# Zeroing the head buffers of a four-layer graph network: issued by SyncE inside the counting stage instead of by ScalarE in a stage of its own

## The chip, the cores and the metric

The kernel runs on one NeuronCore of one Trainium2 chip. The metric is the device time of one execution in microseconds (us). A NeuronCore has TensorE (PE in the profile, with PEld for its weight loads), VectorE (DVE), ScalarE (ACT), GpSimd (POOL) and SyncE (SP), each with a queue of its own, and 16 DMA engines that all of them share. A row with SPq or ACTq is something that the queue of that engine does without computing: here the issue of a DMA.

## The reference

12500 nodes with 64 features, 200000 edges (`src`, `dst`, sorted by `dst`), 32 features to an edge. Four residual layers, each on `relu(layernorm(x))`:

```python
edge_index = jnp.stack([src, dst])
h = jnp.maximum(_layernorm(x, axis=-1), 0.0)
x = x + _L0_gnn_ref(h, edge_index, ...)      # attention, 8 heads: softmax over the edges of one src
h = jnp.maximum(_layernorm(x, axis=-1), 0.0)
x = x + _L1_gnn_ref(h, src, dst, ...)        # edge MLP with gate, sum and max over the edges of one dst
h = jnp.maximum(_layernorm(x, axis=-1), 0.0)
x = x + _L2_gnn_ref(h, edge_index, edge_attr_32, ...)   # two transformer convolutions, softmax over dst
h = jnp.maximum(_layernorm(x, axis=-1), 0.0)
x = x + _L3_gnn_ref(h, edge_index, ...)      # normalised graph convolution
```

The change touches none of this arithmetic. It touches the filling of two buffers in device memory with zeros.

## The kernel before

The edges are padded to 200704 (`NE`), which is 1568 tiles (`ET`) of 128 (`P`); the nodes to 98 tiles (`NT`) of 128. Reductions over the edges of a node (a segment) work on tiles of 128 edges. An edge that begins a segment needs a row of its node's table, and the other edges of the segment need zeros in that place: the "heads" buffers hold these rows, one row to an edge. `C.heads8` is 200704 x 8 and `C.heads128` is 200704 x 128, both float32. They are filled with zeros once, early; later `project` scatters the node rows into them at the segments' starts (POOL rows `heads<-pj_res,pj_idx`), and the edge stages read them tile by tile.

The program is a row of stages. Each stage is an `nc.Block()` in which each engine that takes part has a list of instructions of its own; between two blocks all engines meet at a barrier. An engine that has nothing to do in a block waits at its end. Nothing but these blocks, the order of instructions in one engine's list, and semaphores inside a block sets the order of the work. The early stages are, in order of time:

- `constants` and `read_ids`: the ids are loaded, turned by TensorE, and split by VectorE into low and high digits (`lo_d`, `hi_d`, `lo_s`, `hi_s`).
- `zero_heads`: VectorE fills the tile `zeros` (128 x 4096 float32), then ScalarE's queue issues 53 DMAs from it: 4 of 128 x 3136 words into `heads8`, 49 of 128 x 4096 words into `heads128`. The block has no wait for their landing.
- `count_nodes`: a histogram of the ids. 196 groups of 8 tiles; for each, VectorE makes four one-hot tiles (`hist_low`, `hist_high`, L238) and TensorE does 16 matmuls with them (L292) into two PSUM banks. The one-hot tiles have two buffers. After the loop come short sums (`cnt_d`, `start_d` and so on).
- `node_bounds`: 32 short VectorE instructions, then SyncE stores six small index tables.
- `zeros_written`: a block in which SyncE waits until the 53 DMAs have landed.
- `tile_starts`, `load_nodes`, layer norm, `project`, `head_rows`, `sort_by_src` (all edges are sorted by source; names beginning with `rank_`), and then the four layers' edge stages.

The names in the rows: `heads<-zeros` is the filling, `hist_zero` the first small tile of the count, `hist_ps` its PSUM banks. "PEq L129" names as releaser the barrier of the block at line 129.

Of the kernel before, what the change touches and what calls it, by code (L numbers as in the profile page):

```python
# [12 lines left out]
P = 128  # L29
# [5 lines left out]
NE = ET * P  # L35
# [85 lines left out]
            gp.wait_ge(s.sem, 6)  # L121


def zero_heads(pr, zeros, buffers):


    nc = pr.nc
    made, done = pr.count("zeros_made"), pr.count("zeros_written")
    with nc.Block() as block:  # L129
        @block.vector  # L130
        def _(v):
            v.memset(zeros[:, :], 0.0).then_inc(made.sem, 1)

        @block.scalar
        def _(act):
            act.wait_ge(made.sem, made.at(1))
            for buf in buffers:

                w = buf.shape[1]
                q = -(-w * (NE // P) // zeros.shape[1])  # L140
                while (NE // P) % q:
                    q += 1
                flat = buf.rearrange("(q p r) w -> q p (r w)", p=P, q=q)
                for j in range(q):
                    act.dma_start(flat[j], zeros[:, 0:flat.shape[2]]).then_inc(done.sem, 16)
                    done.passed(16)
    made.passed(1)


def zeros_written(pr):  # L150
    done = pr.count("zeros_written")
    with pr.nc.Block() as block:
        @block.sync
        def _(sp):
            sp.wait_ge(done.sem, done.at(0))


def block_at(b):
# [76 lines left out]
def one_hot(v, iota8, out, digit, g):  # L235

    n = out.shape[1]
    return v.tensor_tensor(out[:, :, :], iota8[:, 0:n, :], digit[:, bass.ds(G * g, G)].unsqueeze(1).to_broadcast([P, n, G]),  # L238
                           ALU.is_equal)


def count_nodes(pr, C):


    nc = pr.nc
    with ExitStack() as ctx:
        low = [[pr.sb(f"hist_low{j}{k}", [P, P, G], BF16, ctx) for k in range(2)] for j in range(2)]
        high = [[pr.sb(f"hist_high{j}{k}", [P, NT, G], BF16, ctx) for k in range(2)] for j in range(2)]
        zero = pr.sb("hist_zero", [P, P], BF16, ctx)
        tot = pr.sb("hist_tot", [P, NT], F32, ctx)  # L250
        run = pr.sb("hist_run", [P, NT], F32, ctx)
        hist = [pr.ps(f"hist_ps{j}", [P, 512], ctx) for j in range(2)]
        pre = pr.ps("hist_pre", [P, 512], ctx)
        zr, onehot, used, summed, copied, dv = (pr.count(n) for n in (
            "hist_zero", "hist_onehot", "hist_used", "hist_summed", "hist_copied", "hist_dve"))
        digits = ((C.lo_d, C.hi_d), (C.lo_s, C.hi_s))
        with nc.Block() as block:
            @block.vector
            def _(v):
                v.memset(zero[:, :], 0.0).then_inc(zr.sem, 1)  # L260
                with v.Fori(0, NGRP // 2) as i:
                    for k in range(2):
                        g = 2 * i + k

                        v.wait_ge(used.sem, g + 1)
                        for j, (lo, hi) in enumerate(digits):
                            one_hot(v, C.iota8, low[j][k], lo, g)
                            ins = one_hot(v, C.iota8, high[j][k], hi, g)
                        ins.then_inc(onehot.sem, 1)
                ch = Chain(v, dv)  # L270
                v.wait_ge(summed.sem, 1)
                for j, (cnt, start) in enumerate(((C.cnt_d, C.start_d), (C.cnt_s, C.start_s))):
                    ch.link(v.tensor_copy(cnt[:, :], hist[j][:, 0:NT]))
                    v.sem_inc(copied.sem, 1)
                    v.wait_ge(summed.sem, j + 2)
                    ch.link(v.tensor_copy(tot[:, :], pre[:, NT:2 * NT]))
                    ch.link(v.tensor_tensor_scan(run[:, :], C.ones[:, 0:NT], tot[:, :], 0.0, ALU.mult, ALU.add))
                    ch.link(v.tensor_tensor(run[:, :], run[:, :], tot[:, :], ALU.subtract))
                    ch.link(v.tensor_tensor(start[:, :], pre[:, 0:NT], run[:, :], ALU.add))

            @block.tensor
            def _(pe):
                pe.wait_ge(zr.sem, 1)
                pe.sem_inc(used.sem, 2)
                for j in range(2):
                    pe.matmul(hist[j][:, 0:NT], zero[:, :], zero[:, 0:NT], start=True, stop=False, skip_group_check=True)
                with pe.Fori(0, NGRP // 2) as i:
                    for k in range(2):
                        pe.wait_ge(onehot.sem, 2 * i + (k + 1))
                        for j in range(2):  # L290
                            for t in range(G):
                                ins = pe.matmul(hist[j][:, 0:NT], low[j][k][:, :, t], high[j][k][:, :, t],  # L292
                                                start=False, stop=False, skip_group_check=True)
                        ins.then_inc(used.sem, 1)
                for j in range(2):
                    ins = pe.matmul(hist[j][:, 0:NT], zero[:, :], zero[:, 0:NT], start=False, stop=True, skip_group_check=True)
                ins.then_inc(summed.sem, 1)
                for j, cnt in enumerate((C.cnt_d, C.cnt_s)):
                    pe.wait_ge(dv.sem, 1 + 5 * j)
                    pe.matmul(pre[:, 0:NT], C.before[:, :], cnt[:, :], start=True, stop=True)  # L300
                    pe.matmul(pre[:, NT:2 * NT], C.ones[:, :], cnt[:, :], start=True, stop=True).then_inc(summed.sem, 1)
# [1673 lines left out]
def load_nodes(pr, C, A, x):  # L1975

    ld, sq = pr.count("x_loaded"), pr.count("deg_rooted")
    with pr.nc.Block() as block:
        @block.sync
        def _(sp):  # L1980
            sp.dma_start(x[:, :, :], A["x"].rearrange("(t p) d -> p t d", p=P)).then_inc(ld.sem, 16)
            sp.wait_ge(ld.sem, 16)

        @block.vector
        def _(v):
            v.tensor_scalar(C.deg_scale[:, :], C.cnt_d[:, :], 1.0, None, ALU.max).then_inc(sq.sem, 1)
            v.wait_ge(sq.sem, 2)
            v.reciprocal(C.deg_scale[:, :], C.deg_scale[:, :]).then_inc(sq.sem, 1)
            v.wait_ge(sq.sem, 3)
            v.tensor_tensor(C.deg_scale[:, :], C.deg_scale[:, :], C.has_d[:, :], ALU.mult)  # L1990

        @block.scalar
        def _(act):
            act.wait_ge(sq.sem, 1)
            act.activation(C.deg_scale[:, :], C.deg_scale[:, :], ACT.Sqrt).then_inc(sq.sem, 1)


def gnn(nc, A, out):
    with ExitStack() as ctx:
        pr = Program(nc, ctx)  # L2000
# [23 lines left out]
        with ExitStack() as early:  # L2024
            C.lo_s, C.hi_s, C.lo_d, C.hi_d = (pr.sb(n, [P, ET], BF16, early) for n in ("lo_s", "hi_s", "lo_d", "hi_d"))
            with ExitStack() as filling:
                zeros = pr.sb("zeros", [P, 4096], F32, filling)
                C.seg_sb = pr.sb("seg_sb", [P, ET], F32, filling)
                read_ids(pr, C)
                zero_heads(pr, zeros, (C.heads8, C.heads128))  # L2030
                count_nodes(pr, C)
                node_bounds(pr, C)
                zeros_written(pr)
            tile_starts(pr, C, 0)
            load_nodes(pr, C, A, x)

            layernorm_relu(pr, C, x, h)
            project(pr, C, h, [(A["L0_gnn_W"], 0)], [], [(T0, 0, 0, D + 8), (S0, 0, D + 8, 8)],
                    heads=[(C.heads128, 0, 2 * D, C.ix_dst[0]), (C.heads8, D + 8, 8, C.ix_src[0])],
                    scores=(A["L0_gnn_dst_attn"], A["L0_gnn_src_attn"]))  # L2040
            head_rows(pr, C, T0, D + 8, C.heads72, C.first_d)
            sort_by_src(pr, C)
# [35 lines left out]
        for layer in ("1", "2"):  # L2078
            w = {n: A["L2_gnn_" + n + layer] for n in ("Wq", "bq", "Wk", "bk", "Wv", "bv", "We", "Ws", "bs")}
# [22 lines left out]
        with nc.Block() as block:  # L2102
            @block.sync
            def _(sp):
                full = N_NODES // P
                sp.dma_start(out[0:full * P, :].rearrange("(t p) d -> p t d", p=P), x[:, 0:full, :]).then_inc(st.sem, 16)
                sp.dma_start(out[full * P:N_NODES, :], x[0:N_NODES - full * P, full, :]).then_inc(st.sem, 16)
                sp.wait_ge(st.sem, 32)
# [24 lines left out]
```

## Time and profile before

| what | value |
|---|---|
| median of 3 runs | 16203.16 us |
| lowest and highest run | 16186.22 and 16300.67 us |
| span of the profiled execution, first to last instruction | 16200.6 us |
| busiest engines over the span | PE 65%, POOL 63%, DVE 44%, ACT 14% |
| mean granted TensorE clock | 0.707 |
| bytes moved | 1489.57 MB |

The profile gives the span of one execution, and no separate time around it. The span lies 2.6 us under the median of the three runs, so a number read from it can be set against the median as it is. The three runs lie 17 us below to 98 us above their median.

### The profile page before, as it was taken

The page shows a single profiled execution, that of the slowest core. Times are in us where ns is not written, and L with a number is a line of the kernel's source. Part 1 is how long each engine was busy: PE and PEld are TensorE (multiplying, and loading weights), DVE is VectorE, ACT ScalarE, POOL GpSimd, SP SyncE. Part 2 cuts the span into 40 slices and gives each one's busy share as a digit, 9 for nine tenths or more (in the row PEclk, how much of TensorE's full clock was granted, in tenths as well). Part 3 has the DMA queues.
Part 4 walks back from the last instruction along what each step waited for, and adds up shares of the span by engine and source line. Part 5 has one row for each costly group of instructions (what it writes and reads, how often), then busy time and mean ns, then how long its engine had stood idle before and what let it go on. Part 6 is the DMA issues. An engine that isn't in the chain of part 4 may idle for free. (4 is left out here: it accounts for less than half of the span.)

```text
span 16200.6 us, 219405 instructions
## 1 busy us (share of the span) xinstructions
PE 10585.1 (65%) x68328; PEld 9007.6 (56%) x68328; DVE 7091.9 (44%) x11156; ACT 2239.7 (14%) x4844; POOL 10129.0 (63%) x11164
## 2 busy tenths in 40 slices
PE   3929999999566236666616788881788882455551
PEld 2817777777455236665614677771577771445451
DVE  3724444444577425656522455552355553211111
ACT  0001111111233111111101111110111110000000
POOL 0055555555566657777752777775777776477776
PEclk9997877777666558888855777775677775555555
DMA  6011111111455347777721555552555552222221
GB/s 282 0 39 42 43 41 41 42 40 42 80 101 101 64 108 192 189 191 190 189 66 40 110 117 121 119 116 46 109 119 119 118 117 53 41 54 53 54 53 38
DMA packets 3584742, 1489.57 MB, mean 92 GB/s; under 512 B 2831101, under 2 KB 3429634, under 8 KB 3577878
## 3 DMA queue, kind: packets, MB, share of 16 engines
q1 hardware_dynamic: 3241538, 823.94, 23.5%
q0 software_dynamic: 325568, 548.54, 14.4%
q10 hardware_dynamic: 17556, 116.14, 1.7%
q8 instruction: 36, 0.59, 0.0%
q14 instruction: 44, 0.36, 0.0%
HBM read 914.41 MB, written 573.34 MB: 92 GB/s over the span
## 5 line engine op out<-in xcount | busy, mean ns | idle before, releaser
L934 POOL DMA_INDIRECT t_rows<-KV,t_index x3136 | 3011.2, 960 | 981.9 <-issue 923.1
L365 POOL DMA_INDIRECT sorted_rows<-rank_row,rank_place x1568 | 1564.8, 998 | 1322.5 <-ACT rank_row L520 875.7
L934 POOL DMA_INDIRECT m_rows<-T,m_index x1568 | 1693.1, 1080 | 492.1 <-issue 455.7
L934 POOL DMA_INDIRECT g_rows<-HN,g_index x1568 | 1479.3, 943 | 631.1 <-issue 477.6
L756 POOL DMA_INDIRECT heads<-pj_res,pj_idx x490 | 484.3, 988 | 1508.9 <-issue 1070.0
L1677 PE MATMUL g_sum_ps<-g_rows,g_same 128*128 128x64 f32 x3136 | 719.3, 424 | 912.2 <-DMA g_rows<-HN,g_index 890.5
L1677 PEld LDWEIGHTS g_sum_ps<-g_rows,g_same 128*128 128x128 f32 x3136 | 683.6, 330 | 989.5 <-issue 989.5
L438 PE MATMUL rank_total<-rank_high,rank_low 128*128 128x294 bf16 (+3 forms) x2744 | 1165.9, 579 | 0.0
L1427 PE MATMUL t_head_ps<-t_heads,t_same 128*128 128x64 f32 x6272 | 1015.9, 330 | 0.0
L1451 PE MATMUL t_sum_ps<-t_vals,t_same 128*128 128x65 f32 x6272 | 1002.9, 327 | 2.6 <-DVE t_vals L1386 2.6
L1660 DVE TENSOR_TENSOR g_same<-g_row_ps,g_seg 128x1024 f32<-128x1024 f32 x196 | 240.0, 1225 | 1721.5 <-PE g_row_ps L1670 1721.5
L1451 PEld LDWEIGHTS t_sum_ps<-t_vals,t_same 128*128 128x128 f32 x6272 | 969.2, 243 | 2.8 <-DVE t_vals L1386 2.8
L1427 PEld LDWEIGHTS t_head_ps<-t_heads,t_same 128*128 128x128 f32 x6272 | 956.2, 241 | 9.6
L818 PE MATMUL pj_trp<-ident,pj_stage 128*64 128x128 f32 x490 | 118.7, 420 | 1155.1 <-DVE pj_stage L779 830.6
L1361 DVE TENSOR_TENSOR t_both<-t_rows,t_edge_ps 128x1024 f32<-128x1024 f32 x392 | 478.6, 1221 | 720.6 <-DMA t_rows<-KV,t_index 693.0
L1829 POOL DMA_INDIRECT n_own<-part,n_index x490 | 477.7, 975 | 439.0 <-DMA n_index<-ix_dst 227.4
L818 PEld LDWEIGHTS pj_trp<-ident,pj_stage 128*64 128x64 f32 x490 | 84.8, 179 | 1184.2 <-issue 1168.2
L1412 PE MATMUL t_edge_ps<-t_ew,t_attrT 128*128 128x256 f32 x1568 | 598.0, 518 | 197.8 <-ACT t_attrT L1459 197.8
L1599 PE MATMUL m_msgT_ps<-ident,m_msg 128*128 128x128 f32 x784 | 180.1, 371 | 822.7 <-DVE m_msg L1564 822.7
L438 PEld LDWEIGHTS rank_total<-rank_high,rank_low 128*128 128x128 bf16 x2744 | 376.7, 148 | 598.7 <-issue 593.3
L1348 DVE TENSOR_TENSOR t_same<-t_row_ps,t_seg 128x1024 f32<-128x1024 f32 x392 | 478.6, 1221 | 523.5 <-PE t_row_ps L1401 519.8
L1401 PE MATMUL t_row_ps<-ident,t_seg 128*128 128x128 f32 x3136 | 531.8, 326 | 108.9 <-DMA t_attr<-in_edge_attr 108.9
(310 smaller groups left out, 23921.4 us busy)
## 6 DMA issues: line engine op xcount, KB each, us to landing
part<-t_out SPq DMA_DIRECT2D x392, 264.0 KB, 5.1
heads<-zeros ACTq DMA_DIRECT2D x49, 2048.0 KB, 48.8
m_heads<-heads SPq DMA_DIRECT2D x196, 512.0 KB
part<-m_out SPq DMA_DIRECT2D x196, 512.0 KB, 5.6
t_heads<-heads SPq DMA_DIRECT2D x392, 256.0 KB
part<-a_out SPq DMA_DIRECT2D x196, 320.0 KB, 2.8
a_rows<-sorted_rows SPq DMA_DIRECT2D x196, 292.0 KB, 3.8
rank_heads<-heads SPq DMA_DIRECT2D x196, 288.0 KB
```

The lines of the kernel that those rows point to most:

```text
L365: gp.indirect_dma_start(C.sorted_rows, bass.IndirectOffsetOnAxis(ap=place[k][:, t:t + 1], axis=0), row[k][:, t, :], None).then_inc(scatter ...
L438: return pe.matmul(total[:, regions.start * NT:regions.stop * NT], low[k % 2][:, :, t], high[k % 2][:, :, t].unsqueeze(1).to_broadcast([P, ...
L756: gp.indirect_dma_start(buf, bass.IndirectOffsetOnAxis(ap=idx[k][:, j, t:t + 1], axis=0), res[k][:, t, c:c + wd], None, bounds_check=NE - ...
L934: gp.indirect_dma_start(self.rows[k][:, t, :], None, self.table, bass.IndirectOffsetOnAxis(ap=self.slot[index][k][:, t:t + 1], axis=0))\
L1348: v.tensor_tensor(same[k % 2][:, :, :], row_ps[:, :].rearrange("p (t e) -> p t e", t=G), seg_of(k).unsqueeze(2).to_broadcast([P, G, P]), A ...
L1361: ch.link(v.tensor_tensor(both[:, :, :, :], rows[:, :, :].rearrange("p t (j d) -> p t j d", j=2), edge_ps[:, :].rearrange("p (t d) -> p t ...
L1401: ins = pe.transpose(row_ps[:, t * P:(t + 1) * P], seg_of(k)[:, t:t + 1].to_broadcast([P, P]), C.ident[:, :])
L1412: ins = pe.matmul(edge_ps[:, q * 256:(q + 1) * 256], attrT[:, q, :], ew[:, :, :].rearrange("p q d -> p (q d)"), start=True, stop=True)
L1427: ins = pe.matmul(head_ps[:, t * HW:(t + 1) * HW], same[k % 2][:, t, :], slots["heads"][k][:, t, :], start=True, stop=True)
L1451: ins = pe.matmul(sum_ps[:, sum_at(t):sum_at(t) + W], same[k % 2][:, t, :], vals[:, t, :], start=True, stop=True)
L1677: ins = pe.matmul(sum_ps[:, t * D:(t + 1) * D], same[k][:, t, :], io.rows[k][:, t, :], start=True, stop=True)
L1829: gp.indirect_dma_start(rows[:, t, :], None, src, bass.IndirectOffsetOnAxis(ap=index[k][:, q, t:t + 1], axis=0)).then_inc(got[k].sem, 16)
```

## The change

`zero_heads` and `zeros_written`, two blocks, go. The tile `zeros` is now filled by VectorE as its second instruction inside the block of `count_nodes`, behind the filling of `hist_zero` and ahead of the loop over one-hot tiles. In the same block SyncE, which had nothing to do there, waits for the tile, issues the same 53 DMAs, and waits for all of them to land. Sizes, sources and destinations of the DMAs stay as they are.

```diff
...
-def zero_heads(pr, zeros, buffers):
...
-    with nc.Block() as block:
-        @block.vector
-        def _(v):
-            v.memset(zeros[:, :], 0.0).then_inc(made.sem, 1)
-
-        @block.scalar
-        def _(act):
-            act.wait_ge(made.sem, made.at(1))
-            for buf in buffers:
...
-                for j in range(q):
-                    act.dma_start(flat[j], zeros[:, 0:flat.shape[2]]).then_inc(done.sem, 16)
-                    done.passed(16)
-    made.passed(1)
-
-
-def zeros_written(pr):
-    done = pr.count("zeros_written")
-    with pr.nc.Block() as block:
-        @block.sync
-        def _(sp):
-            sp.wait_ge(done.sem, done.at(0))
+def zero_buffers(zeros, buffers):
+
+    for buf in buffers:
+        w = buf.shape[1]
+        q = -(-w * (NE // P) // zeros.shape[1])
+        while (NE // P) % q:
+            q += 1
+        flat = buf.rearrange("(q p r) w -> q p (r w)", p=P, q=q)
+        for j in range(q):
+            yield flat[j], zeros[:, 0:flat.shape[2]]
...
-def count_nodes(pr, C):
+def count_nodes(pr, C, zeros, buffers):
...
+        zeros_made, zeros_written = pr.count("zeros_made"), pr.count("zeros_written")
         digits = ((C.lo_d, C.hi_d), (C.lo_s, C.hi_s))
         with nc.Block() as block:
+            @block.sync
+            def _(sp):
+                sp.wait_ge(zeros_made.sem, 1)
+                n = 0
+                for rows, source in zero_buffers(zeros, buffers):
+                    sp.dma_start(rows, source).then_inc(zeros_written.sem, 16)
+                    n += 16
+                sp.wait_ge(zeros_written.sem, n)
+
             @block.vector
             def _(v):
                 v.memset(zero[:, :], 0.0).then_inc(zr.sem, 1)
+                v.memset(zeros[:, :], 0.0).then_inc(zeros_made.sem, 1)
                 with v.Fori(0, NGRP // 2) as i:
...
                 read_ids(pr, C)
-                zero_heads(pr, zeros, (C.heads8, C.heads128))
-                count_nodes(pr, C)
+                count_nodes(pr, C, zeros, (C.heads8, C.heads128))
                 node_bounds(pr, C)
-                zeros_written(pr)
```

The order of VectorE's instructions from the end of `read_ids` into the counting loop, before (each UNCONDITIONAL_BRANCH is the way into or out of a block):

```order
L213 CAST hi_s<-ids_digit 128x1568
L188 UNCONDITIONAL_BRANCH
L130 UNCONDITIONAL_BRANCH
L132 MEMSET zeros 128x4096
L129 UNCONDITIONAL_BRANCH
L258 UNCONDITIONAL_BRANCH
L260 MEMSET hist_zero 128x64
L261 UNCONDITIONAL_BRANCH
```

and the same place in the changed kernel:

```order
L175 CAST hi_s<-ids_digit 128x1568
L150 UNCONDITIONAL_BRANCH
L230 UNCONDITIONAL_BRANCH
L232 MEMSET hist_zero 128x64
L233 MEMSET zeros 128x4096
L234 UNCONDITIONAL_BRANCH
```

One block boundary is gone from between the two fills, and they have changed places.

SyncE's queue from the loading of the ids to the tables of `tile_starts`, before:

```order
L192 DMA ids_raw<-in_src 98x16x128
L188 UNCONDITIONAL_BRANCH
L583 UNCONDITIONAL_BRANCH
L588 DMA ix_dst<-nb_out 128x98 x3
L588 DMA ix_src<-nb_out 128x98 x3
L556 UNCONDITIONAL_BRANCH
L153 UNCONDITIONAL_BRANCH
L152 UNCONDITIONAL_BRANCH
L603 UNCONDITIONAL_BRANCH
L605 DMA ts_last<-dst_col 128x1568
```

and in the changed kernel:

```order
L154 DMA ids_raw<-in_src 98x16x128
L150 UNCONDITIONAL_BRANCH
L221 UNCONDITIONAL_BRANCH
L226 DMA heads<-zeros 128x3136 x4
L226 DMA heads<-zeros 128x4096 x49
L220 UNCONDITIONAL_BRANCH
L556 UNCONDITIONAL_BRANCH
L561 DMA ix_dst<-nb_out 128x98 x3
L561 DMA ix_src<-nb_out 128x98 x3
L529 UNCONDITIONAL_BRANCH
L576 UNCONDITIONAL_BRANCH
L578 DMA ts_last<-dst_col 128x1568
```

The 53 DMAs have come from ScalarE's queue into SyncE's, ahead of the index tables, and the block at L152 is gone.

## Rows read from the trace of the kernel before

**Rows 1.** The page: busy time, then TensorE's clock and DMA in 40 slices.
```profile
PE 10585.1 (65%) x68328; PEld 9007.6 (56%) x68328; DVE 7091.9 (44%) x11156; ACT 2239.7 (14%) x4844; POOL 10129.0 (63%) x11164
...
PEclk9997877777666558888855777775677775555555
DMA  6011111111455347777721555552555552222221
GB/s 282 0 39 42 43 41 41 42 40 42 80 101 101 64 108 192 189 191 190 189 66 40 110 117 121 119 116 46 109 119 119 118 117 53 41 54 53 54 53 38
```

**Rows 2.** Busy time by stage; columns: window, length, PE, PEld, DVE, ACT, POOL, clock, DMA, GB/s.
```profile
0.00:258.70 258.70, 5.49 (x32) 5.19 (x32) 24.46 (x18) 0.00 (x0) 3.15 (x10) 1.00 0.88 366
258.70:834.80 576.10, 570.45 (x3148) 458.21 (x3148) 443.38 (x795) 0.00 (x0) 0.00 (x0) 1.00 0.08 34
...
1225.00:4090.00 2865.00, 2865.00 (x19978) 2182.05 (x19977) 1234.15 (x1564) 543.18 (x979) 1556.05 (x1559) 0.77 0.16 41
```

**Rows 3.** Timeline of 0 to 275 us; start, duration, engine, line, operation, idle before.
```profile
44.03 3.47 DVE L132 MEMSET zeros<- 128x4096 f32 x1 [8.66 <-PEq L188]
47.54 210.69 ACTq L145 DMA_DIRECT2D heads<-zeros  x53
258.74 0.11 DVE L260 MEMSET hist_zero<- 128x64 uint32 x1 [211.23 <-PEq L129]
...
259.09 0.69 DVE L238 TENSOR_TENSOR hist_low<-iota,lo_d 128x1024 bf16<-128x1024 bf16 x1 [0.24 <-PEq L284]
```

**Rows 4.** The 53 filling DMAs (line 145): issue times and landing.
```profile
L145 ACTq DMA_DIRECT2D heads<-zeros x53: 338/4264/8737, 47.5 to 254.3; - x53
...
DMA to landing us min/median/max: 5.2/48.2/51.8
```

**Rows 5.** Waits of SyncE's queue between 40 and 860 us.
```profile
SPq L257 <- PEq L257: 576.6, 1, 576.6
SPq L129 <- PEq L129: 215.5, 1, 215.5
...
SPq L152 <- PEq L152: 0.2, 1, 0.2
```

**Rows 6.** Windows of the filling, and of two loads on SyncE's queue.
```profile
47.50:303.50 256.00, 42.43 (x235) 34.05 (x236) 34.98 (x65) 0.00 (x0) 0.00 (x0) 1.00 1.00 426
855.80:873.30 17.50, 0.00 (x0) 0.00 (x0) 1.27 (x4) 1.57 (x2) 0.00 (x0) 1.00 0.92 184
4.40:13.40 9.00, 0.00 (x0) 0.00 (x0) 0.00 (x0) 0.00 (x0) 0.00 (x0) 1.00 0.71 178
```

**Rows 7.** Equal windows of the counting loop, the first two beside the filling.
```profile
262.00:282.00 20.00, 20.00 (x112) 16.09 (x111) 14.99 (x27) 0.00 (x0) 0.00 (x0) 1.00 0.99 422
282.00:302.00 20.00, 20.00 (x113) 16.06 (x112) 15.73 (x28) 0.00 (x0) 0.00 (x0) 1.00 1.01 429
...
400.00:420.00 20.00, 20.00 (x113) 16.09 (x111) 15.46 (x29) 0.00 (x0) 0.00 (x0) 1.00 0.00 0
700.00:720.00 20.00, 20.00 (x112) 16.10 (x111) 15.46 (x29) 0.00 (x0) 0.00 (x0) 1.00 0.00 0
```

**Rows 8.** Timeline of the end of the count.
```profile
834.53 0.26 DVE L279 TENSOR_TENSOR start_s<-hist_pre,hist_run 128x98 f32<-128x98 f32 x1
835.34 0.21 DVE L562 TENSOR_SCALAR has_d<-cnt_d 128x98 f32<-128x98 f32 x1 [0.55 <-PEq L257]
```

**Rows 9.** DMA issues of the filling: count, KB each, us to landing.
```profile
heads<-zeros ACTq DMA_DIRECT2D x49, 2048.0 KB, 48.8
heads<-zeros ACTq DMA_DIRECT2D x4, 1568.0 KB, 10.3
```

**Rows 10.** Windows of the sorting stage, at a high and a low clock.
```profile
2400.00:2500.00 100.00, 100.00 (x756) 73.22 (x754) 47.53 (x60) 19.92 (x36) 60.15 (x61) 0.88 0.18 46
3600.00:3700.00 100.00, 100.00 (x634) 77.42 (x632) 39.08 (x49) 16.65 (x30) 49.99 (x51) 0.67 0.14 37
```

More of the change, by code:

```diff
@@ L121, in _ @@
             gp.wait_ge(s.sem, 6)
-def zero_heads(pr, zeros, buffers):
-    nc = pr.nc
-    made, done = pr.count("zeros_made"), pr.count("zeros_written")
-    with nc.Block() as block:
-        @block.vector
-        def _(v):
-            v.memset(zeros[:, :], 0.0).then_inc(made.sem, 1)
-        @block.scalar
-        def _(act):
-            act.wait_ge(made.sem, made.at(1))
-            for buf in buffers:
[L139 to L143, printed above, removed]
-                for j in range(q):
-                    act.dma_start(flat[j], zeros[:, 0:flat.shape[2]]).then_inc(done.sem, 16)
-                    done.passed(16)
-    made.passed(1)
-def zeros_written(pr):
-    done = pr.count("zeros_written")
-    with pr.nc.Block() as block:
-        @block.sync
-        def _(sp):
-            sp.wait_ge(done.sem, done.at(0))
+def zero_buffers(zeros, buffers):
[7 more added lines that the diff above has]
+            yield flat[j], zeros[:, 0:flat.shape[2]]
 def block_at(b):
```

## The prediction

> **What bounds the kernel now.** I read the page first. Over the span no engine is full: PE has 65%, POOL 63% [rows 1]. Stages with different limits follow each other, so those shares say nothing of what one early stage is worth. The slices of DMA say more: the first 405 us move 282 GB/s, a rate that no later slice reaches, and the next slice moves nothing [rows 1]. Something large is written at the very start, and only there.
>
> The windows by stage show who works meanwhile. From 0 to 258.7 us PE is busy for 5.49 us and DVE for 24.46, with 16 DMA engines at 0.88; from 258.7 to 834.8 us PE is busy for 570.45 of 576.10 us, with DMA at 0.08 [rows 2]. So there are two stages side by side in time, one that uses only DMA and one that uses hardly any.
>
> The timeline shows what holds the first of them. VectorE fills `zeros` in 3.47 us, ScalarE's queue then takes 210.69 us to issue 53 DMAs, and VectorE's next instruction comes after 211.23 us of idle time, released by the barrier of that block [rows 3]. The block doesn't wait for the data. What it waits for is the issuing itself: an issue takes 0.338 us at its shortest and 4.264 at the median, and a DMA lands up to 51.8 us after it was issued [rows 4]. The queue takes only so many DMAs ahead, and then it moves at the pace of the bytes. The last is issued at 254.3 us [rows 4], and the transfers end at about 303 us, inside the count [rows 6]. SyncE's waits give the same two stages from the side of an idle engine: 215.5 us for the filling's block, 576.6 us for the count's [rows 5].
>
> **The change, part by part.**
>
> *The filling's block goes.* Its barrier released the count at 258.74 us. The count's block now follows `read_ids` directly, so its first instruction, the `hist_zero` fill, stands where the `zeros` fill stood, at 44.03 us [rows 3]. That is 258.74 - 44.03 = 214.71 us earlier.
>
> *The fill of `zeros` stays on the path.* It is now ahead of the first one-hot tile on VectorE. Before, the first one-hot tile began 0.35 us after the start of `hist_zero` (259.09 - 258.74), of which 0.24 was a wait for TensorE's queue [rows 3]. Now 0.11 + 3.47 us of fills, with some 0.04 between instructions, stand there, and TensorE's word arrives under them. The first one-hot tile begins at 44.03 + 3.62 = 47.65 us, against 259.09: **211.4 us earlier**. Had `zeros` been filled elsewhere the gain would be 3.3 us more; it isn't. TensorE waits for the one-hot tiles and moves by the same amount.
>
> *The issuing moves to SyncE.* The queue of SyncE is empty in this block, before as after, so nothing stands behind the 53 issues except the index tables, which come a block later. With ScalarE's duration SyncE is busy issuing from 47.65 to about 258 us. The count's own work lasts from the first one-hot tile to the end of `start_s`, 259.09 to 834.79 us [rows 3, 8], that is 575.7 us, and now ends at 623.4 us. The issuing is hidden with 365 us to spare and costs nothing. Nobody on ScalarE waited for these issues either, except by the barrier.
>
> *The wait for the landing moves into the count.* The bytes are 49 x 2048 + 4 x 1568 KB = 106624 KB = 109.2 MB [rows 9], and at 426 GB/s [rows 6] they take 256 us: landed at about 304 us, 319 us before the count ends. No row shows SyncE's queue with DMAs of this shape. From below, it is as fast as ScalarE's, since each of these stores has the same 128 partitions by 16 KB. From above I take the slowest large transfers on SyncE's queue, the loads of the ids at 178 GB/s [rows 6]; these have shorter runs and the start of a transfer in their nine microseconds, so the bound is far. It gives 109.2 / 0.178 = 613 us, landed at 661, and so 38 us beyond the count. I take ScalarE's 426 GB/s, the row of the same transfer; the 38 us are kept for the range.
>
> *The loop beside the DMAs.* Before, some 42 us of the loop ran beside the filling, now 256 us. Four windows of 20 us hold 112, 113, 113 and 112 matmuls, the first two at 422 and 429 GB/s, the others at none [rows 7]. A cost of one matmul in 112 would be the most that such a count could hide: 0.9% of 256 us is 2 us either way. I take nothing.
>
> *The block `zeros_written` goes.* SyncE's own wait in it was 0.2 us [rows 5]; a barrier between two blocks costs VectorE 0.55 us from the end of one instruction to the start of the next [rows 8]. Between these I take **0.5 us**, as this one also held the branches into a block. It can't cost more, since the data had landed 540 us before.
>
> The sum is 211.4 + 0.5 = 211.9 us. Behind the count no instruction is added or reordered, and the scatters into the heads buffers still begin only after the wait. The span of 16200.6 us lies 2.6 us under the median, and I subtract from the median: 16203.2 - 211.9 = **15991.3 us**, 1.31% less.
>
> *A rule that speaks against it.* The median issue took 4.264 us and the shortest 0.338 [rows 4]. The Trainium skill (DMA: Bandwidth & Descriptors, Issuing engines are not separate DMA queues) says that DMAs of all issuing engines run on the same 16 DMA engines, and that spreading the issuing only saves "the time on the sequencer it takes to initiate the DMA, which is usually small relative to the DMA itself". By that rule alone the gain is the bare initiation, and by the row it is the whole held-up queue; the trace sides with the row, since the barrier at 258.74 us waited for the queue.
>
> **The rivals.**
>
> *A: the bytes are the price, whoever issues them.* All of the 109.2 MB must still be written, and if the loop slowed down by what the transfers take, only the bare issues would come off: 53 x 0.338 = 17.9 us, and 0.5 for the block, so 16184.8 us. This is the result that the page's rule would suggest. For it: DMA share is 1.00 through the filling [rows 6], so anything in the loop that needs a DMA would stand in line. Against it: the loop uses no DMA of its own, and the windows of the loop do not change [rows 7].
>
> *B: SyncE's queue is slow.* At 178 GB/s the count's block ends 38 us late: 16029 us, still 1.07% faster. To cancel the gain, the landing would have to come at 623 + 212 = 835 us, which is 109.2 MB in 787 us or 139 GB/s. Both of its loads are above that [rows 6].
>
> *C: the clock takes it back, and more.* The sorting stage is 2865 us in which PE is always busy, at a mean granted clock of 0.77 [rows 2], which changes from window to window: 756 matmuls in 100 us at 0.88, 634 at 0.67 [rows 10]. That is 122 matmuls for 0.21 of clock, 5.8 per hundredth. The stage does 19978 in 2865 us, 697 per 100 us. The change takes away 211 us in which PE rested, and if TensorE had to pay for that rest later, this is where. To lose 212 us the stage must take 3077 us, 649 per 100 us: 48 fewer, a mean clock of 0.69. That is the point from which the kernel becomes slower than before; at 0.67 over the whole stage, 634 per 100 us, it takes 3151 us, and the kernel 16277 us. Against it: the count already runs 576 us without rest at a clock of 1.00, and the 390 us between the count and the sort, in which PE does little, stay [rows 2]. Half such a drop, to 0.73, would give about 16090 us and count as no change.
>
> *D: the change doesn't do what it says.* Were the count held until the filling is done, the time would stay at about 16203 us. VectorE's queue holds no wait for the filling, and the two fills stand next to each other in the order above, so I hardly believe it.
>
> **How the numbers follow.** Forecast as above: 0.87. B as far as its bound: 0.03, faster still. C in part, between 16045 and 16203 us: 0.05. A: 0.02. D: 0.01. C in full, slower: 0.02. The likeliest case gives 15991 us. Its own range comes from the scatter of the three runs, 17 us below to 98 above the median: 15974 to 16089 us. For the range asked for I go down to 15960, which takes in the 2 us of the loop and a lucky clock in the sort, and up to 16100, which takes in B and half of C. One per cent of the median is 162 us, about what a measurement of this kernel can tell from no change; the forecast has 50 us more than that. Faster by over 1%: 0.88, the forecast and B less a little for scatter. Within 1%: 0.10. Slower: 0.02.
>
> **What would show it.** In the profile of the changed kernel the timeline should have the first one-hot tile at about 47.7 us, the last instruction of the count at 623 us, the 53 issues in SyncE's queue ending near 258 us, and the wait at the end of SyncE's block released by the other engines and not by a DMA. The loop should hold 112 or 113 matmuls in 20 us from the first window on. The sort should begin near 1013 us and again last about 2865 us at 0.77. A count that ends later than 623 us, released by `heads<-zeros`, is B; a loop that is slower until 304 us is A; a sort longer by 50 us or more at a lower clock is C. A gap in the program behind the sort, of which I have read only the totals, would make me wrong in a way that I haven't priced.

## The result, and the profile after

| | median | runs, lowest to highest |
|---|---|---|
| before | 16212.06 us | 4, 16186.22 to 16300.67 |
| changed | 15980.97 us | 4, 15959.39 to 16011.24 |

The ratio is 0.9848, with a 95% interval of 0.9821 to 0.9876; the two medians by themselves give 0.9857. The forecast was 15991.3 us, a ratio of 0.9869, and the kernel is faster by 1.5%. The profiled execution of the changed kernel has a span of 15957.6 us, 243 us less than before.

The page of the changed kernel, summary and slices:

```profile
span 15957.6 us, 219383 instructions
...
PE 10631.3 (67%) x68328; PEld 9047.9 (57%) x68328; DVE 7089.7 (44%) x11156; ACT 2240.0 (14%) x4844; POOL 10112.4 (63%) x11164
...
PEclk9987877786666568888755777775777775555555
DMA  6011111112555167777612555542555551222221
GB/s 286 22 38 41 42 42 42 41 42 42 101 102 102 39 161 192 191 194 191 171 33 61 118 119 118 118 101 62 109 118 118 119 118 42 45 53 53 53 53 38
```

Against [rows 1] the busy times are the same within half a per cent; only the span is shorter. No engine works less. What went is time in which none of the engines computed, and only DMAs ran.

The timeline of the changed kernel from the end of `read_ids`, and at the end of the count (start, duration, engine, line, operation, idle before it and what ended that):

```profile
43.33 0.11 DVE L232 MEMSET hist_zero<- 128x64 uint32 x1 [7.82 <-PEq L150]
...
44.25 3.47 DVE L233 MEMSET zeros<- 128x4096 f32 x1 [0.80 <-PEq L257]
47.63 0.63 DVE L200 TENSOR_TENSOR hist_low<-iota,lo_d 128x1024 bf16<-128x1024 bf16 x1
47.74 8.29 SPq L226 DMA_DIRECT2D heads<-zeros  x8
...
622.69 0.26 DVE L252 TENSOR_TENSOR start_s<-hist_pre,hist_run 128x98 f32<-128x98 f32 x1
623.80 0.21 DVE L535 TENSOR_SCALAR has_d<-cnt_d 128x98 f32<-128x98 f32 x1 [0.85 <-DVEq L220]
```

The first one-hot tile stood at 259.09 us [rows 3] and stands at 47.63: 211.46 us earlier, with 211.4 forecast. The end of `start_s` was at 834.79 [rows 8] and is at 622.95, 211.8 us earlier. The next block's first instruction now comes 0.85 us after it, where it was 0.55.

The 53 DMAs and the waits of SyncE's queue, in the same kernel:

```profile
L226 SPq DMA_DIRECT2D heads<-zeros x53: 375/4349/11995, 47.7 to 259.4; - x53
...
DMA to landing us min/median/max: 5.3/50.5/55.3
```

```profile
SPq L220 <- PEq L220: 311.5, 1, 311.5
SPq L220 <- DMA heads<-zeros: 47.9, 1, 47.9
```

Two waits stand at the end of SyncE's block, one after the other. For 47.9 us it waits for the last zeros to land, and then for 311.5 us for the other engines. The second number is the slack of the filling: so much longer could it have lasted. The last zeros land at 623.2 - 311.5 = 311.7 us. The windows show the same loop beside the DMAs and without them:

```profile
60.00:80.00 20.00, 20.00 (x113) 16.11 (x111) 15.46 (x29) 0.00 (x0) 0.00 (x0) 1.00 1.02 433
...
200.00:220.00 20.00, 20.00 (x112) 16.11 (x111) 15.48 (x29) 0.00 (x0) 0.00 (x0) 1.00 1.02 432
...
400.00:420.00 20.00, 20.00 (x112) 16.12 (x111) 15.73 (x28) 0.00 (x0) 0.00 (x0) 1.00 0.00 0
```

Behind the count the layer norm's first row begins at 661.9 us against 873.3, and the sorting's first load at 1010.0 against 1221.4: 211.4 us both times. So the change itself is worth 211.4 us in this trace. The profile's 243 us hold 31.6 us more, which arise later, in instructions that the change doesn't touch. The experiments take these up too.

### The profile page after: what moved, and what is told of

Its sections match the earlier page's. It is cut to its first block and busy times, and to the rows that moved or that the text cites. A ratio compares the mean times of both kernels' runs of the same rounds, so it can differ in the third digit from the quotient of the medians.

```text
span 15957.6 us, 219383 instructions
## 1 busy us (share of the span) xinstructions
PE 10631.3 (67%) x68328; PEld 9047.9 (57%) x68328; DVE 7089.7 (44%) x11156; ACT 2240.0 (14%) x4844; POOL 10112.4 (63%) x11164
```

## The experiments

Three questions: is it the overlap or the queue, do the bytes cost anything beside the count, and where do the further 31.6 us come from?

**Only the queue changed (e1_sp_own_stage).** The kernel before, with the filling in its own block, issued by SyncE:

```diff
-        @block.scalar
+        @block.sync
         def _(act):
             act.wait_ge(made.sem, made.at(1))
```

> The kernel before, with one word changed: the filling keeps a block of its own, but SyncE issues the 53 DMAs instead of ScalarE. My theory (the gain is the overlap with the count, the issuing engine is worth nothing): the filling's block again holds the count until about 259 us, the time is that of the kernel before, 16210 us within 0.3%, and the first one-hot tile starts at 259 us give or take 5. Rival (the gain comes from the change of queue): 15980 to 16000 us. Rival B (SyncE's queue is slow): the block gets longer, up to 660 us, and the time up to 16600 us.

Measured: 16215.59 us, median of 10 runs, beside 16221.59 for the kernel before on the same chip; ratio 0.999 (0.9967 to 1.0013). The timeline of this kernel:

```profile
47.56 212.61 SPq L145 DMA_DIRECT2D heads<-zeros  x53
260.66 0.11 DVE L260 MEMSET hist_zero<- 128x64 uint32 x1 [213.12 <-PEq L129]
```

SyncE needs 212.61 us for what took ScalarE 210.69 [rows 3], and the barrier holds the count for as long. In the timeline SyncE's queue takes 1.9 us more, and the timing leaves at most 0.33% for a gain by the queue. The rival that SyncE's queue is slow falls.

**Only the overlap changed (e2_act_in_count).** The changed kernel, with ScalarE issuing inside the count:

```diff
         with nc.Block() as block:
-            @block.sync
+            @block.scalar
             def _(sp):
                 sp.wait_ge(zeros_made.sem, 1)
```

> The changed kernel, but ScalarE issues the 53 DMAs inside the counting block, and waits there for their landing. My theory: 15980 us within 0.3%, first one-hot tile at 47.7 us, end of the count at 623 us. If the engine mattered, this would lie between the changed kernel and the one before.

Measured: 15991.93 us; ratio 0.9851 (0.9826 to 0.9876). The layer norm begins at 661.9 us, as in the changed kernel. Together with e1 this settles the question: in a block of its own the filling holds the count for some 211 us on either queue, and inside the count it holds nothing on either. The overlap brings the whole gain that the timing can see.

**Twice the bytes (e5_fill_two), three times (e6_fill_three).** The edit of the first; the second has `range(2)`:

```diff
-                count_nodes(pr, C, zeros, (C.heads8, C.heads128))
+                spare = [pr.dram(f"spare{j}", (NE, 2 * D)) for j in range(1)]
+                count_nodes(pr, C, zeros, (C.heads8, C.heads128, *spare))
```

> The changed kernel with 102 DMAs instead of 53: a spare buffer of the size of heads128, read by nobody, is filled with zeros as well (extra work, on purpose). 109.2 + 102.8 MB at 426 GB/s land at 47.7 + 256 + 241 = 545 us, 78 us before the count ends. My theory (bytes are free until the count ends): time and end of the count as in the changed kernel, 15980 us and 623 us, the loop at 112 to 113 matmuls in 20 us beside 497 us of filling. Rival A (bytes cost wherever they go): 241 us more of full DMA make the loop longer; even 1% of it would show as 2 to 3 us at the end of the count, a bare price for the bytes as 241 us more.

Measured: 15984.09 us beside 16206.36 before; ratio 0.9864 (0.9844 to 0.9885). Windows and SyncE's waits of this kernel:

```profile
300.00:320.00 20.00, 20.00 (x113) 16.03 (x112) 15.45 (x29) 0.00 (x0) 0.00 (x0) 0.50 1.02 430
500.00:520.00 20.00, 20.00 (x112) 16.06 (x111) 15.44 (x28) 0.00 (x0) 0.00 (x0) 0.50 1.01 427
```

```profile
SPq L220 <- PEq L220: 64.3, 1, 64.3
SPq L220 <- DMA spare<-zeros: 48.5, 1, 48.5
```

The slack has fallen from 311.5 to 64.3 us, and nothing else moved: the layer norm begins at 662.0 us, and from the first one-hot tile to the end of `start_s` the count takes 575.9 us. It took 575.3 in the first profile of the changed kernel and 575.9 in the second (e3), so the profiles of one and the same kernel differ by 0.6 us, and 102.8 MB more beside the count cost no more than that. This is the cleanest statement against the rival that the bytes have a price wherever they go.

> The same with two spare buffers, 151 DMAs, 314.8 MB (extra work, on purpose). They land at 47.7 + 256 + 482 = 786 us, 163 us after the count's own work. My theory, and rival B's threshold: the block now ends with a wait on heads<-zeros, node_bounds begins at about 787 us, and the time is 15980 + 163 = 16143 us. The rest is now behind the count and not ahead of it: if idle time ahead of the later stages costs more than its length (the timed difference of before and after, some 240 us, is above the 212 us of the timeline), this shows as more than 163 us, up to 190.

Measured: 16167.38 us, median of 12 runs; ratio 0.9985 (0.997 to 1.0001), so the whole gain but 0.15% is gone. The timeline of this kernel at the count's end, and SyncE's wait:

```profile
623.30 0.26 DVE L252 TENSOR_TENSOR start_s<-hist_pre,hist_run 128x98 f32<-128x98 f32 x1
...
800.36 0.21 DVE L535 TENSOR_SCALAR has_d<-cnt_d 128x98 f32<-128x98 f32 x1 [176.80 <-PEq L220]
```

```profile
SPq L220 <- DMA spare<-zeros: 49.6, 1, 49.6
```

The count's work ends at 623.6 us as ever, and then VectorE stands for 176.80 us. The wait for the other engines has shrunk to 0.2 us in SyncE's list; what holds the end of the block is the wait for the DMA. That is how the rival "the filling becomes the bound" looks in a profile. (My expectation named `heads<-zeros`; the last DMAs of this block are those of the spare.) The price is 176 us (layer norm at 837.9 against 661.9) and not the 163 that I had. The windows of this kernel's end of filling tell why:

```profile
47.70:784.00 736.30, 570.42 (x3146) 457.43 (x3146) 442.95 (x795) 0.00 (x0) 0.00 (x0) 0.50 1.01 426
...
788.00:792.00 4.00, 0.00 (x0) 0.00 (x0) 0.00 (x0) 0.00 (x0) 0.00 (x0) 0.50 0.06 25
...
796.00:800.00 4.00, 0.00 (x0) 0.00 (x0) 0.00 (x0) 0.00 (x0) 0.00 (x0) 0.50 0.05 20
```

Up to 784 us the rate is the forecast 426 GB/s. Then a share of 0.05 to 0.07, that of one of the 16 DMA engines, is still at work for some 13 us. The trace has its packets of 16 KB one right behind the other, 0.611 us each, and never two at once. This engine lags behind the others, and only its end ends the wait. The timed difference to e5_fill_two is 183 us against 176 in the timelines, so rest behind the count costs its length, within what these runs can tell. The profile is of the fastest of the 12 runs, 16101.95 us, and its span says little of the median.

**The slow transfer (e7_short_runs).** The same bytes in runs of 512 bytes:

```diff
+        if w == 2 * D:
+            flat = buf.rearrange("(q r p) w -> q p r w", p=P, q=q)
+            for j in range(q):
+                yield flat[j], zeros[:, 0:flat.shape[2] * w].rearrange("p (r w) -> p r w", w=w)
+            continue
         flat = buf.rearrange("(q p r) w -> q p (r w)", p=P, q=q)
```

> The changed kernel, with the same bytes written to heads128 in runs of 512 bytes instead of 16 KB (each of the 49 DMAs has 128 partitions with 32 rows of 512 bytes). This is the slow transfer of rival B. My theory: even at 178 GB/s, the rate of the ids' loads, it would land at 640 us and cost 17 us; at about 260 GB/s, which the edge MLP's slices reach at full share (190 / 0.73), it lands near 460 us and costs nothing: 15980 us within 20, and the wait of SyncE's block ends with the other engines. Rival B: lands after 640 us, and the time is up by as much as that is beyond 623.

Measured: 15985.08 us; ratio 0.9861 (0.9836 to 0.9885). Windows and waits of this kernel:

```profile
200.00:220.00 20.00, 20.00 (x113) 16.09 (x112) 15.72 (x28) 0.00 (x0) 0.00 (x0) 1.00 1.03 285
...
400.00:420.00 20.00, 20.00 (x113) 16.09 (x112) 15.72 (x28) 0.00 (x0) 0.00 (x0) 1.00 1.03 286
```

```profile
SPq L225 <- PEq L225: 199.4, 1, 199.4
...
SPq L225 <- DMA heads<-zeros: 10.0, 1, 10.0
```

The rate falls from 426 to some 286 GB/s, the landing comes at about 424 us, and 199.4 us of slack are left. The layer norm begins at 661.8 us. Rival B's bound, 178 GB/s, was too pessimistic for these bytes: runs of 512 bytes alone don't bring it about.

**The changed kernel again (e3_changed_again).**

> The changed kernel once more, to see whether the 31 us by which its profile is shorter than the shift of the count (243 against 211.5 us) are the change's own or the scatter of the later stages. Theory 'scatter': the shift at the end of the layer norm is again 211.4 us, and the sorting, the edge MLP and the other edge stages differ from the first profile of the changed kernel by several us each, either way; ratio 0.987 within 0.002. Theory 'own': sort 6 us and edge MLP 16 us shorter than in the kernel before once more, span 15958 us within 5.

Measured: 15977.15 us; ratio 0.9845 (0.9816 to 0.9873); span of the profile 15970.2. Neither theory is met as I wrote it. The layer norm began at 663.3 us and the sort at 1012.2, 210.0 and 209.2 us earlier than before and not 211.4, so the lead itself scatters by some 2 us. The sort took 26 us less than in the kernel before, where 'own' asked for 6 less, and the span is 12 us above the 15958 of 'own'. The edge MLP's stores lasted 2162 us here, 2143 in the first profile of the changed kernel and 2159 in that of before, so its 16 us were scatter. The ratio, 0.9845, lies outside 0.987 within 0.002, though. The sorting lies between its first load and the next stage's gather; in the first profile of the changed kernel, and in e6_fill_three, these rows are

```profile
L318 SPq DMA_DIRECT2D rank_src<-src_col x196: 332/333/587, 1010.0 to 3825.7; - x196
...
L602 POOL DMA_INDIRECT hr_rows<-S,first_s x16: 938/958/975, 3915.6 to 3934.4; - x16
```

```profile
L318 SPq DMA_DIRECT2D rank_src<-src_col x196: 332/333/600, 1185.4 to 3966.3; - x196
...
L602 POOL DMA_INDIRECT hr_rows<-S,first_s x16: 938/956/977, 4045.9 to 4064.8; - x16
```

and give 2905.6 and 2860.5 us for the same instructions. Over all nine profiles (e4 is described below; the clock is the mean granted one of the sort):

| kernel | sort, us | clock of the sort | span without the sort, us |
|---|---|---|---|
| before | 2912.2 | 0.77 | 13288.4 |
| e1, own stage | 2893.9 | 0.78 | 13283.5 |
| changed | 2905.6 | 0.77 | 13052.0 |
| e2, ScalarE in the count | 2915.3 | 0.77 | 13075.1 |
| e3, changed again | 2886.2 | 0.78 | 13084.0 |
| e4, x load too | 2911.8 | 0.77 | 13044.2 |
| e5, fill two | 2934.7 | 0.76 | 13071.0 |
| e7, short runs | 2930.4 | 0.76 | 13076.5 |
| e6, fill three | 2860.5 | 0.79 | 13239.7 |

The sort scatters over 74 us with no relation to the change: 2903 us on average in the two kernels with a stage of their own, 2914 in the five with the overlap and the same early stages (changed, e2, e3, e5, e7). What it goes with is the granted clock, as it can where TensorE is busy for 98.5% of the time. Each of the nine sorts has the same 19994 matmuls, and the order by length is the order by clock, from 2860.5 us at 0.79 to 2934.7 at 0.76. The prediction's price, 5.8 matmuls in 100 us for each hundredth of clock, comes to 17 fewer of 697, or some 73 us, for these three hundredths. Without the sort, the averages are 13286 and 13072 us, 214 apart, with 211.4 in the timeline. So the 31.6 us of the first pair of profiles are 6.6 in the sort, 16.4 in the edge MLP (2158.9 against 2142.5 us), and the rest in smaller pieces of the later stages, and other pairs have other signs: with the sort, the same averages are 203 us apart. The timed medians differ by 231 us in the result above, by 244 in e3 (16221.6 less 15977.2), by 224 between e1 and e2, and by 222 and 221 in e5 and e7 (16206.4 less 15984.1 and less 15985.1). All are above 211.4, by ten to thirty microseconds; the scatter of single runs is larger, and whether some ten of them belong to the change these runs can't tell. That stays open.

**Two more things under the count (e4_x_load_too).** GpSimd fills `zeros`, and SyncE loads `x` in the count's block, ahead of the filling:

```diff
+            @block.gpsimd
+            def _(gp):
+                gp.memset(zeros[:, :], 0.0).then_inc(zeros_made.sem, 1)
+
             @block.sync
             def _(sp):
+                sp.dma_start(x[:, :, :], x_in.rearrange("(t p) d -> p t d", p=P)).then_inc(x_loaded.sem, 16)
                 sp.wait_ge(zeros_made.sem, 1)
...
+                sp.wait_ge(x_loaded.sem, 16)
                 sp.wait_ge(zeros_written.sem, n)
...
-                v.memset(zeros[:, :], 0.0).then_inc(zeros_made.sem, 1)
...
-        @block.sync
-        def _(sp):
-            sp.dma_start(x[:, :, :], A["x"].rearrange("(t p) d -> p t d", p=P)).then_inc(ld.sem, 16)
-            sp.wait_ge(ld.sem, 16)
```

> The changed kernel, with two more things taken into the counting block: GpSimd fills the tile of zeros (3.47 us leave VectorE's path), and SyncE loads x there, ahead of the filling, instead of in the block of load_nodes, which took 17.4 us. Expected: first one-hot tile at 44.2 us, 3.4 us earlier; load_nodes about 2.5 us instead of 17.4; together 18 us off the changed kernel, 0.11%, which the timing can hardly tell but the timeline can: layer norm starts at about 643.6 us instead of 661.9. Rival: GpSimd's fill is slower than VectorE's or holds VectorE's one-hot tiles up, and part of the 3.4 us is given back.

Measured: 15966.68 us; ratio 0.9838 (0.9805 to 0.9872), which the timing can't tell from the changed kernel's. The timeline can:

```profile
43.16 3.52 POOL L224 MEMSET zeros<- 128x4096 f32 x1 [39.19 <-POOLq L150]
43.21 0.87 SPq L228 DMA_DIRECT2D x<-in_x  x1
...
43.59 0.69 DVE L200 TENSOR_TENSOR hist_low<-iota,lo_d 128x1024 bf16<-128x1024 bf16 x1 [0.24 <-PEq L263]
...
643.14 6.69 DVE L635 TENSOR_REDUCE ln_mean<-x 128x98 f32<-128x6272 f32 x1 [0.30 <-PEq L1957]
```

GpSimd fills in 3.52 us, as fast as VectorE, while VectorE makes its first tiles in the usual 0.69 us. The first one-hot tile comes 4.0 us earlier than in the changed kernel, where 3.4 were expected. The layer norm begins at 643.1 us, 18.8 earlier; 18.3 were expected. It is the same step once more, on a smaller wait. By the timeline it is the better version, by a tenth of a per cent that the timing doesn't show.

## Why the prediction was right

- *What bounds the early stage.* Right. The block was held by ScalarE's queue, which moves at the pace of the bytes, and not by ScalarE: e1 puts SyncE in its place and finds 212.61 us.
- *The term 211.4 us.* Measured 211.46. Inside it one piece was wrong and another covered it, which I had not foreseen. I had the `zeros` fill start right behind the `hist_zero` fill; it started 0.92 us after it, with 0.80 us of idle time in between. But `hist_zero` came at 43.33 us and not at 44.03. This isn't scatter. Where `hist_zero` is the first instruction behind `read_ids`, VectorE's idle time ahead of it is 7.82 to 7.84 us (seven profiles), where `zeros` is the first it is 8.66 (before and e1), and the 0.80 us between the two fills come back in all six profiles that have them in this order. Counted from the end of VectorE's last instruction in `read_ids`, the `zeros` fill starts after 8.66 us in one order and after 7.83 + 0.11 + 0.80 = 8.74 in the other, and `hist_zero` fitted in ahead of it. What `zeros` waits for in these 0.8 us no run shows. In e4, where it isn't VectorE's, the first tile is 4.0 us earlier and not 3.4.
- *The 0.5 us for `zeros_written`.* Found and lost again. The lead over the kernel before was 211.46 us at the loop's start, 211.84 at its end and 211.54 at the first instruction of `node_bounds`, since the barrier out of the count now takes 0.85 us where it took 0.55. Then comes the place of the block that went. The next load on SyncE's queue, before and after:

```profile
849.13 0.34 SPq L605 DMA_DIRECT2D ts_last<-dst_col  x1
```

```profile
636.90 0.34 SPq L578 DMA_DIRECT2D ts_last<-dst_col  x1
```

The lead is 212.2 us here, some 0.6 more, as forecast. But VectorE's first instruction on the loaded table comes 4.54 us after that issue before and 5.24 after, and the lead is 211.5 us again; at the layer norm it is 211.3. Two more kernels with the overlap have 5.41 (e3) and 4.64 us (e5), so this load scatters by as much as the term. The net of the term was nothing.
- *The landing at 304 us.* The rate was right (425 to 426 GB/s), the end was 311.7 us. I took it from the filling in a block of its own, which did end at 305 us, in the kernel before and in e1. Beside the count one DMA engine ends later (last section). Hidden here, it cost 13 us in e6.
- *The loop beside the DMAs, nothing.* Right, and for twice the bytes as well (e5).
- *Rival A* falls with e5, *rival B* with e1 and e7; what it would look like, with the wait on the DMA, e6 shows. *Rival D* is excluded by the first timeline.
- *Rival C, the sort's clock.* It was given 0.07. Half of its reasoning is borne out: the sort's length does follow its granted clock, at the price that I read from two windows. The other half is not. The mean clock of the sort is 0.76 to 0.79 in the seven profiles in which TensorE no longer rests for 211 us ahead of the count, and 0.77 and 0.78 in the two in which it does. The averages, 2914 and 2903 us, are 11 us apart, within the scatter. No loss of the size that the rival needs goes with the missing rest, and the timed gain is above the timeline's 211.4 us, not below.
- *The total.* 15991.3 forecast, 15980.97 measured, and the medians' difference is 231 us where 211.9 were forecast. The mechanism accounts for 211.4 of it; the other 20 us are those left open under e3, and that they made the time shorter and not longer is no merit of the forecast. The range, 15960 to 16100 us, rested on the scatter of three runs. The median lies in it; of the eight timed runs of the changed kernel, 15951.70 to 16011.24, two lie below it, 15951.70 and 15959.39.

## What to carry to other kernels

A stage that only issues DMAs, and waits for no data, can still last about as long as its bytes. This one did: 210.69 us of issuing for 256 us of transfer. The sign is the median of an issue beside its shortest (4.264 against 0.338 us here). Such a stage belongs inside a compute stage that uses no DMA, and how much fits is read afterwards from the two waits at the end of the issuing engine's block: the one on the DMA is the landing, the one on the other engines is the slack. Which engine issues made no difference here; what stood behind the barrier did. Leave room for a landing some microseconds later than the bytes over the rate give.

## What the runs showed that I had not expected

**The granted clock of the count is one of two levels, and its time doesn't care.** Windows of the changed kernel and of e5_fill_two over the whole count (the third number from the end is the clock):

```profile
47.60:623.40 575.80, 569.81 (x3146) 458.69 (x3146) 443.06 (x795) 0.00 (x0) 0.00 (x0) 1.00 0.45 190
```

```profile
47.60:623.90 576.30, 570.42 (x3146) 457.44 (x3146) 443.09 (x795) 0.00 (x0) 0.00 (x0) 0.50 0.87 368
```

At 1.00, 2.4 GHz, and at 0.50, 1.2 GHz, the same 3146 matmuls, nearly all of 98 columns, keep TensorE busy for 569.81 and 570.42 us. In e5 the clock had fallen between 22 and 30 us, after the 32 transposes of `read_ids` had ended and TensorE rested:

```profile
15.00:22.00 7.00, 5.01 (x32) 4.82 (x32) 6.40 (x5) 0.00 (x0) 0.00 (x0) 1.00 0.00 0
22.00:30.00 8.00, 0.00 (x0) 0.00 (x0) 7.79 (x7) 0.00 (x0) 0.00 (x0) 0.61 0.39 101
```

The changed kernel rested just as long after its 32 transposes, and its same window is at 1.00:

```profile
22.00:30.00 8.00, 0.00 (x0) 0.00 (x0) 7.79 (x7) 0.00 (x0) 0.00 (x0) 1.00 0.39 101
```

So the rest alone doesn't decide it. In e5 the clock stayed at 0.50 through 576 us of unbroken matmuls and rose only in the sort (0.68 in the window of 1012 to 1020 us). e3 and e6 had the low level too, the other profiles the high one. From 22 to 1012 us the two levels differ by 0.50, which over a run of 16000 us is 0.03 of the mean, as much as the runs at 0.67 and those at 0.70 differ by. The time doesn't go with it: of the changed kernel's runs, 16011.24 us went with 0.670 and 15977.70 with 0.671, 15959.39 and 15984.24 with 0.701. So the mean clock of a span says nothing before one knows which stage it comes from: half the clock cost the count 0.6 us at most, and three hundredths less went with 74 us more in the sort.

**One DMA engine lags, beside the count only.** In the changed kernel one of the 16 works on for some 7 us after the others:

```profile
300.00:304.00 4.00, 4.00 (x24) 3.23 (x23) 3.36 (x7) 0.00 (x0) 0.00 (x0) 1.00 1.06 451
304.00:308.00 4.00, 4.00 (x24) 3.23 (x23) 2.72 (x6) 0.00 (x0) 0.00 (x0) 1.00 0.06 25
308.00:312.00 4.00, 4.00 (x24) 3.23 (x23) 3.34 (x7) 0.00 (x0) 0.00 (x0) 1.00 0.05 20
```

e2, e3 and e4 show the same, e5 some 14 us after 497 us of filling, and e6 some 13 after 736. The length of the filling isn't the cause: the same 53 DMAs in a block of their own, in the kernel before and in e1, have a share of 0.01 from 304 to 308 us and none after, though their last 45 us run beside the count too. In e7, with runs of 512 bytes, no tail is seen either. What the count takes from the one engine no run shows.
